# One of four shared-expert windows runs behind the routed groups, and the routing is packed into the first two windows

**Trace summary.** The page is one execution under the profiler, slowest core; times in us unless marked ns, Lnnn a source line. Parts: engine busy times, 40 slices in busy tenths (PEclk is TensorE's granted clock), DMA queues, the critical chain, the costliest instruction groups (busy, mean ns, idle before and its releaser), DMA issues.

```text
span 1073.1 us, 16229 instructions
## 1 busy us (share of the span) xinstructions
PE 877.6 (82%) x6127; PEld 612.4 (57%) x6127; DVE 667.7 (62%) x1279; ACT 512.5 (48%) x657; POOL 207.8 (19%) x216
## 2 busy tenths in 40 slices
PE   5887999998999999999999999999992314625653
PEld 4434777775575676677667887777881312612212
DVE  6277458545546656656665666666542976766983
ACT  4523412234544545564456455556522996424651
POOL 5000010570011011012111111010111000546554
PEclk8899999999999999999999999999996555556665
DMA  9993005349466567657666777766555362024127
GB/s 332 355 370 142 1 1 197 147 176 310 145 195 197 186 181 212 213 173 224 203 203 201 235 239 243 241 216 205 179 195 155 118 204 104 1 89 147 40 72 202
DMA packets 136509, 194.41 MB, mean 181 GB/s; under 512 B 10108, under 2 KB 86012, under 8 KB 136173
## 3 DMA queue, kind: packets, MB, share of 16 engines
q1 hardware_dynamic: 124267, 162.95, 45.7%
q0 software_dynamic: 11184, 30.09, 10.5%
q10 hardware_dynamic: 978, 0.30, 0.1%
HBM read 145.63 MB, written 47.69 MB: 180 GB/s over the span
## 4 chain that ended last, share of the span: by engine, by line
PE 53%; DVE 18%; DMA 10%; ACT 8%; issue 7%; POOL 3%; SPq 1%; DVEq 0%; ACTq 0%; POOLq 0%
PE ps L1884 29%; PE ps L1894 14%; DMA xbs<-xs_rows 4%; ACT wbuf L826 3%; DVE wbuf L1292 3%; DMA area<-n_L_ffn_shared_up_w_dram 2%; PE ps L1904 2%; PE ps L1874 2%; PE ps L1806 2%; POOL xg_rows L691 1%; DMA area<-og_rows,back 1%; DMA acc_rows<-xbs,slot 1%; DVE hbuf L1272 1%; PE ps L1778 1%; POOL area L715 1%
## 5 line engine op out<-in xcount | busy, mean ns | idle before, releaser
L1884 PE MATMUL ps<-area,wbuf 128*128 128x256 f16 (+11 forms) x3840 | 439.2, 276 | 1.1 <-ACT area L816 1.1
L1884 PEld LDWEIGHTS ps<-area,wbuf 128*128 128x128 f16 x3840 | 372.9, 98 | 59.9 <-issue 3.4
L1292 DVE SCALAR_TENSOR_TENSOR wbuf<-area,wbuf 128x2048 f16<-128x2048 f32 x96 | 217.3, 2290 | 110.8 <-ACT wbuf L826 110.8
L1894 PE MATMUL ps<-wbuf,area 128*128 128x512 f16 (+5 forms) x960 | 211.7, 380 | 0.2
L826 ACT ACTIVATE wbuf<-area 128x2048 f16<-128x2048 f32 x96 | 179.9, 1905 | 0.0
L636 POOL DMA_INDIRECT acc_rows<-xbs,slot x40 | 64.8, 1619 | 509.9 <-DVE xbs L1325 346.2
L1894 PEld LDWEIGHTS ps<-wbuf,area 128*128 128x128 f16 (+5 forms) x960 | 98.6, 104 | 104.0 <-DVE area L1281 1.7
L1272 DVE SCALAR_TENSOR_TENSOR hbuf<-ps,sil 128x512 f32<-128x512 f32 (+11 forms) x112 | 60.6, 541 | 76.0 <-PE ps L1884 75.9
L797 ACT ACTIVATE sil<-ps 128x512 f32<-128x512 f32 (+11 forms) x112 | 53.0, 473 | 91.3 <-PE ps L1884 91.3
L804 ACT CAST area<-hbuf 128x512 f16<-128x512 f32 (+5 forms) x48 | 28.6, 595 | 123.2 <-DVE hbuf L1272 123.2
L807 ACT CAST area<-hbuf 128x304 f16<-128x304 f32 (+5 forms) x64 | 27.6, 431 | 99.1 <-DVE hbuf L1272 99.1
(11 more groups left out here) (354 smaller groups left out, 951.4 us busy)
## 6 DMA issues: line engine op xcount, KB each, us to landing
area<-_L_ffn_gate_up_proj_dram SPq DMA_DIRECT2D x128, 512.0 KB, 4.5
area<-in_L_ffn_down_proj_dram SPq DMA_DIRECT2D x32, 1024.0 KB, 7.3
xs_rows<-area SPq DMA_DIRECT2D x1, 17192.5 KB, 50.2
area<-in_L_ffn_Wg_dram SPq DMA_DIRECT2D x8, 1024.0 KB, 5.8
xbs<-xs_rows SPq DMA_DIRECT2D x24, 264.5 KB, 9.0
area<-in_L_ffn_Wd_dram SPq DMA_DIRECT2D x8, 512.0 KB, 6.6
acc_rows<-rtb POOLq DMA_DIRECT2D x1, 2304.0 KB, 14.6
wbuf<-in_x_dram SPq DMA_DIRECT2D x4, 512.0 KB, 5.9
```

What stands on the lines that cost most here:

```text
L1292: dve.scalar_tensor_tensor(out=wbuf[:, at, 1, c * CH:(c + 1) * CH], in0=stage[:, n % NSTG, :], scalar=WSCALE, in1=wbuf[:, at, 0, c * CH:(c ...
L1884: last = pe.matmul(to[:, j * n:(j + 1) * n], wbuf[:, par, wh, n0:n0 + P], xT(at, n)[:, xh * CC + k, :], start=first, stop=(k == CC - 1 and ...
L1894: last = pe.matmul(to[0:m, :], hT(n)[:, kk, hh, b0:b0 + m], wbuf[:, par, wh, n0:n0 + C], start=(kk == 0 and hh == 0 and wh == 0), stop=(kk ...
```

**Starting point.**

| what | value |
|---|---|
| time, median of 3 | 1077.53 us (1069.5 to 1079.69) |
| profiled execution: time, span | 1074.81 us, 1073.1 us |
| TensorE busy, share of span | 877.6 us, 82% |
| VectorE, ScalarE, GpSimd busy | 667.7, 512.5, 207.8 us |
| ScalarE busy in 840 to 880 us | 40.00 of 40 us |
| TensorE busy in 820 to 840 us | 0.63 of 20 us, granted clock 0.50 |
| chain share of L1904 (down product of blocks of 64 rows or fewer, 8 blocks) | 2% |
| GpSimd's 32 scatters: first start, last start | 194.57 us, 237.82 us |

**Reference program.**

```python
probs = jax.nn.softmax(x @ router_weight, axis=-1)
top_vals, top_idx = jax.lax.top_k(probs, 4)
...
h = jax.nn.silu(gate) * up                    # for each of 16 experts
routed = jnp.einsum('te,eth->th', aff, expert_out)
sh = jax.nn.silu(x @ shared_gate_w) * (x @ shared_up_w)
shared = sh @ shared_down_w
return (routed + shared).reshape(B, S, H)
...
x = x + _L1_conv_ref(_ln_c(x), ...)           # needs every token's sum
# second layer's weights, per expert: round(w / mean(|w|)) clipped to -1..1
```

**Patch.** One shared window of the four moves behind the routed groups, as a window of its own with the shared weights loaded and converted a second time; its token rows (blocks 6 and 7) are parked in DRAM. The read-back of the accumulated rows, the sums and the statistics of six of eight token blocks stand in that window. Routing steps move earlier within the first two windows, the place count is made in window 0, and the prefix over tiles takes fewer operations. The first group's row transposes stand behind the last early window instead of within its down product. The branch for overflow rows stands ahead of the late window, on every engine. Down products of blocks of 32 rows or fewer use four parts of the array instead of two.

```diff
-    wide = [SWIN] * NSW + list(SIZES)
+    wide = [SWIN] * NEARLY + list(SIZES) + [SWIN] * NLATE     # 3, 16 groups, 1
+    R0, R1 = NEARLY, NEARLY + E0
...
+        def parts_of(m):
+            return 4 if m <= P // 4 else 2 if m <= P // 2 else 1
...
             def routing_0(at):
                 if at == 0:
                     route_softmax()
+                    route_more()
                 elif at == 1:
-                    route_more()
+                    route_same()
                 elif at == 2:
-                    route_same()
-                elif at == 3:
                     route_mask()
+                elif at == 4:
+                    route_counts()
+                    route_places()
+                    route_order()
             def routing_1(at):
                 if at == 0:
-                    route_counts()
-                    route_places()
+                    route_over()
                 elif at == 1:
-                    route_order()
+                    route_tables()
+                    route_rows_of()
                 elif at == 2:
-                    route_over()
+                    route_slots(range(K0))
                 elif at == 3:
-                    route_rows_of()
-                elif at == 4:
-                    route_slots(range(K0))
                     route_rows()
-                    route_tables()
                     route_done()
...
-            def router_last(at):
+            def router_work(at):
                 if at == 0:
                     last_logits()
-            def router_count(at):
-                if at == 0:
+                elif at == 3:
                     count_places()
...
-                        if w + 1 == NSW and b == 1 and kk in (1, 3, 5) and kk // 2 < len(blocks[NSW]):
-                            rows_T(NSW, kk // 2)
                     last.then_inc(s_down, 1)
+                if w + 1 == R0:
+                    for b in range(len(blocks[R0])):
+                        rows_T(R0, b)
...
+            def late_sums(at):
+                if at == 3:
+                    sums(0, 2)
+                    dve.wait_ge(s_comb, 1)
+                    stats(0, res[:, 0, :])
+                    stats(1, res[:, 1, :])
+                elif at == 4:
+                    sums(2, 4)
+                    sums(4, 8)
+                    dve.wait_ge(s_comb, 3)
+                    for i in range(2, NEARLY * SWIN // P):
+                        stats(i, res[:, i, :])
...
             dve.end_ifs()
+            window(R1, late_sums if NLATE == 1 else nothing)
...
             dve.sem_inc(s_over, 1)
-            for i in range(TT):
-                for j, (i0, _) in enumerate(SUMS):
-                    if i == i0:
-                        dve.wait_ge(s_stage[j], ...)
-                dve.tensor_tensor(res[:, i, :], res[:, i, :], gring[:, i, :], ALU.add).then_inc(s_comb, 1)
-                dve.wait_ge(s_comb, i + 1)
+            dve.wait_ge(s_shd, TT)
+            for i in range(NEARLY * SWIN // P, TT):
                 stats(i, res[:, i, :])
-                if i == 3:
-                    weight_scale(0)
+            weight_scale(0)
             weight_scale(1)
```

More of the change, by code:

```diff
@@ L320, in metaformer_kernel @@
         s_vw = sem("s_vw")
+        s_vrow = sem("s_vrow")
+        s_vact = sem("s_vact")
+        s_vdve = sem("s_vdve")
+        s_vpe = sem("s_vpe")
+        s_vost = sem("s_vost")
+        s_late = sem("s_late")
         s_comb = sem("s_comb")
@@ L407, in chunk_landed, with routed, group, token_block @@
             return sum(32 if m % NPC < 4 else 16 for m in range(n % NSTG, n + 1, NSTG))
+        s_acc = s_stage
+        ACC0 = [chunk_landed(GROUPS * NPC - 1 - (GROUPS * NPC - 1 - j) % NSTG) for j in range(3)]
         def slots_used(w, b):
-            return sum(len(blocks[v]) > b for v in range(NSW, w + 1))
+            return sum(len(blocks[v]) > b for v in range(R0, w + 1))
+        def parts_of(m):
+            return 4 if m <= P // 4 else 2 if m <= P // 2 else 1
         def halves_before(w):
-            return sum(blocks[v][-1][1] <= P // 2 for v in range(NSW, w))
+            return sum(parts_of(blocks[v][-1][1]) - 1 for v in range(R0, w))
+        def routed(w):
+            return R0 <= w < R1
+        def group(w):
+            return 0 if w < R0 else min(w, R1) - R0 + 1
+        def token_block(w, b):
+            return (w if w < R0 else w - E0) * (SWIN // P) + b
+        partial = [rtb[:, :], xbf_t[:, 3136:3136 + C], xbf_t[:, 3136 + C:3136 + 2 * C]]
         def slot_before(w, b):
-            last = max((v for v in range(NSW, w) if len(blocks[v]) > b), default=None)
-            return None if last is None else block0[last] + b + 1 - block0[NSW]
+            last = max((v for v in range(R0, w) if len(blocks[v]) > b), default=None)
+            return None if last is None else block0[last] + b + 1 - block0[R0]
         block = ctx.enter_context(nc.Block())
@@ L489, in _ @@
                          zrow.bitcast(I32).unsqueeze(1).to_broadcast([P, XROWS // P, XW // 2])).then_inc(s_zx, 16)
+            for b in range(NLATE * SWIN // P):
+                i = R0 * (SWIN // P) + b
+                sp.wait_ge(s_xhi, i + 1)
+                sp.wait_ge(s_xlo, i + 1)
+                sp.dma_start(late_dram[b * P:(b + 1) * P, 0:C], xbs[:, i, 0:2 * C].bitcast(I32)).then_inc(s_late, 16)
             sp.wait_ge(s_ord, 1)
-            for w in range(NSW, NWIN):
-                r = w - NSW
-                e = sp.value_load(ordi[0:1, r:r + 1], min_val=0, max_val=E0 - 1)
+            for w in range(R0, R1 + 1):
+                if routed(w):
+                    r = w - R0
+                    e = sp.value_load(ordi[0:1, r:r + 1], min_val=0, max_val=E0 - 1)
                 for c in range(NPC):
-                    n = NPC * (r + 1) + c
+                    n = NPC * group(w) + c
                     if c == 5:
                         for b, (b0, m) in enumerate(blocks[w]):
-                            if r == 0:
+                            if w == R0:
                                 sp.wait_ge(s_scat, 16 * TT * K0)
+                                sp.wait_ge(s_late, 16 * NLATE * SWIN // P)
                             elif slot_before(w, b) is not None:
-                                sp.wait_ge(s_xtr, block0[NSW] + slot_before(w, b))
+                                sp.wait_ge(s_xtr, block0[R0] + slot_before(w, b))
                                 sp.wait_ge(s_slot, slot_before(w, b))
-                            sp.dma_start(xs[0:m, b, :].bitcast(I32),
-                                         xs_dram[BASES[r] + b0:BASES[r] + b0 + m, :]).then_inc(s_xsl[b], 16)
+                            if routed(w):
+                                sp.dma_start(xs[0:m, b, :].bitcast(I32),
+                                             xs_dram[BASES[r] + b0:BASES[r] + b0 + m, :]).then_inc(s_xsl[b], 16)
+                            else:
+                                sp.dma_start(xs[0:m, b, 0:2 * C].bitcast(I32), late_dram[b0:b0 + m, 0:C])\
+                                    .then_inc(s_xsl[b], 16)
                     if n - NSTG < NPC:
@@ L509, in _ @@
                         sp.wait_ge(s_lo, n - NSTG - NPC + 1)
-                    load_chunk(stage[:, n % NSTG, :], s_stage[n % NSTG], e, c)
+                    if routed(w):
+                        load_chunk(stage[:, n % NSTG, :], s_stage[n % NSTG], e, c)
+                    else:
+                        load_shared(n, c)
             nov = sp.value_load(ntile[0:1, 0:1], min_val=0, max_val=MAXOV)
@@ L522, in _ @@
                     sp.end_ifs()
-            sp.end_ifs()
-            for m in range(E1 + 1):
[L526 to L531, removed]
+                sp.wait_ge(s_vend, nov + 1)
+                for c in range(NPC):
+                    load_shared_piece(vst[:, c, :], s_vw, c)
+                sp.wait_ge(s_vdve, nov * VDVE + NPC)
+                sp.sem_inc(s_adding, 1)
+            sp.end_ifs()
+            for w in range(R1 + 1, NWIN):
+                for b, (b0, m) in enumerate(blocks[w]):
+                    sp.wait_ge(s_xtr, block0[R0] + slot_before(w, b))
+                    r0 = (w - R1) * SWIN + b0
+                    sp.dma_start(xs[0:m, b, 0:2 * C].bitcast(I32), late_dram[r0:r0 + m, 0:C]).then_inc(s_xsl[b], 16)
+            sp.wait_ge(s_vend, 1)
+            for j, (i0, i1) in enumerate(SUMS):
+                sp.dma_start(gring[:, i0:i1, :], acc_dram[i0 * P:i1 * P, :].rearrange("(t p) n -> p t n", p=P))\
+                    .then_inc(s_acc[j], 16)
+            for m in range(E1 + 1):
                 if m < 3:
-                    sp.wait_ge(s_lo, E0 * NPC)
+                    sp.wait_ge(s_lo, (GROUPS - 1) * NPC)
                 elif m == 3:
@@ L628, in _ @@
                                             xbs[:, i, :].bitcast(I32), None).then_inc(s_scat, 16)
-            for w in range(NSW, NWIN):
+            for w in range(R0, R1):
```

(110 more changed lines are left out.)

193 lines of the change are left out of this document (101 added, 92 removed).

**Forecast.** TensorE was taken to set the pace to the last group, and ScalarE's weight work waits for the flag behind the last window. Sum: 1077.5 - 0 + 4, about 1081 us; 1068 to 1091 in 8 of 10 cases.

**After the run.** Slower: a run takes 1.7% more time than it did.

The changed kernel took 1094.83 us (median of 4 runs, 1092.59 to 1096.4) against 1076.88 us before, a ratio of 1.017 (95% interval 1.0132 to 1.0208). Timed again on another chip it took 1087.42 us against 1073.47, a ratio of 1.0124 (1.0088 to 1.0159). So it is slower by 1.2 to 1.7%, 14 to 18 us. In the profile of the first of these two timings the stage ahead of the windows took 4.6 us longer than in that of the second, with the same code (VectorE's first hidden rows at 127.9 and at 123.3 us; mean granted clock in 90 to 120 us 0.79 and 0.89).

A forecast was written before the change was run, and what follows sets the result against it.

The forecast's parts named there:

- The groups start 7 us earlier: Start of the routed groups: packing VectorE's routing steps ends that chain an estimated 5 to 9 us earlier, groups about 7.
- 51.2 were forecast: Ahead of the groups: 51.2 us from finished destinations to first loaded rows, a chain that does not shrink.
- TensorE waits some 20 us ahead of the groups: Between the early windows and the routed groups: TensorE stands waiting some 20 us for the groups to start.
- Four-part products save 5 us: Down products in the groups: four-part products for four of eight blocks save an estimated 5 us.
- The groups end at 794 instead of 806: End of the last routed group on TensorE: near 794, against products ending at 806.0 us before.
- The branch costs 5 us ahead of the late window: Overflow branch, now ahead of the late window: costs about 5 us, judged by 5.7 us in the old profile.
- TensorE ends near 831 and the flag comes at 832: Behind the groups: with 32.4 us of late window TensorE ends near 831; the flag releasing ScalarE comes near 832.
- From the first rounding to the sigmoid ScalarE needs 70 us that do not shrink: ScalarE's weight work behind the flag: 70 us to the sigmoid; first rounding at about 838, 5 us later than before.
- VectorE's normalisation starts at the old time: VectorE behind the late window: its normalisation starts at about the same time as before the change.

**Why the prediction was wrong.**

The forecast was 1081 us, most likely no change beyond 1%; measured were 1094.8 us, and 1087.4 us on a second chip, each 14 to 18 us above the kernel before. The main cause: the moved window left its old place empty instead of letting the groups start there, and it lengthened what stands behind the groups. The scatter of the rows still ran when the third window ended, TensorE sat idle for 20.2 us, and so the first group started at 249.6 to 254.2 us against 250.6 before, while the tail from the last group to the sigmoid grew from 91.5 to 109.3 us. With only the window put back in front, and the old seam with it, the kernel took 1076.6 us, as before; with half of the scatter left out of the changed kernel the idle time went, the first group started at 230.6 us, and it took 1073.0 us.

The forecast named this mechanism and sized the idle time right. What failed is the gain that it set against it. By its own figures the groups ended 12 us earlier (794 instead of 806) and the tail grew by some 17 us (to 908 for the sigmoid, which stood at 902.7); measured were 2.1 us and 17.8 us. Step by step, beside the execution of the changed kernel whose early stage took as long as the one before (first hidden rows at 123.3 us, before at 122.8):

- The groups start 7 us earlier, since the packed routing ends 5 to 9 us earlier: **this step failed.** They started 1.0 us earlier. The routing's end came only 2.7 us closer to the first hidden rows. The estimate of 5 to 9 us named no rows. Not seen was that VectorE idles (3.8 and 4.6 us) where the next routing step stands, in its program, behind hidden rows that TensorE has yet to make, and that the place count stalls TensorE for 3.1 us in window 0, so that window 1's first hidden rows come 40.7 us behind those of window 0, before 35.5. From the destinations to the first rows it was 52 us; 51.2 were forecast, right.
- TensorE waits some 20 us ahead of the groups: 20.2 and 20.3 us. Right.
- Four-part products save 5 us: each of the four blocks fell from 2.76 to 1.47 us, 5.2 us in all. But the stretch from the first group's start to the last one's end fell from 560.5 to 559.4 us only. So the saving did not arrive as a shorter stretch: **this term failed too**. 2.4 us went into the last group, whose gate and up products now hold the transposes of the late window's rows and a wait for them (20.2 us, before 17.8). Where the rest went stays open. The restart at a low clock does not explain it: with half of the scatter left out there was none, and the stretch was 560.0 us. Nor is 1.1 us a firm figure: two other kernels with the same code in that stretch (ScalarE's chain shortened, the late window's products cut) had 557.2 and 554.7 us. With the window back in front it was 553.0 us.
- The groups end at 794 instead of 806: a misread row. The 5.19 us of the down product that ended at 806.0 are the first of the last group's two blocks; the second ended at 811.1. The changed kernel's groups ended at 809.0. Of the 15 us between, 6 are the start, 5 the row, 4 the stretch.
- The branch costs 5 us ahead of the late window: 0.6 us. The 5.7 us that it was taken from were the same second block. So one block was missed in one place and charged in another, 5 us each time; that the two cancel in the sum is luck.
- TensorE ends near 831 and the flag comes at 832: it ended at 841.1, 10 us late by the start (6) and the stretch (4). The flag came at 843.3, behind VectorE's sums and statistics of six blocks. These and the drain ahead of them hold it nearly as long as TensorE does: with two thirds of the late window's products left out, the distance from the last group to the flag fell from 34.3 to 27.6 us only.
- From the first rounding to the sigmoid ScalarE needs 70 us that do not shrink: 69.0 us. Right, but it is not ScalarE alone. With 12 us of its work left out the tail fell by 4.7 us only, and the sigmoid then waited for VectorE.
- VectorE's normalisation starts at the old time: it started 10.9 us later (842.1, and now 853.0), because the last two blocks' statistics now wait for the late window (they were done 7.1 us later) and because, in VectorE's program, the normalisation now waits behind them for the first two weight sums, which ScalarE starts only at the flag (waits of 0.7 and 2.5 us). This is why the shorter ScalarE chain helped so little.

The Trainium skill's page "Perfetto Trace Analysis", section "Optimization Strategy", says that interleaving regimes in which different engines are the busiest one may improve the time. The traces agree as far as the seam goes: TensorE was busy for 0.63 of 20 us there before, and the window did fill that. They also show what the move needed besides: that the place which it left could be used.

**What to carry to other kernels.**

Work that is moved from one place to another gains time at the place that it leaves, and only if the next thing can start there; find what releases that next thing, and if it is a chain that the moved work had been hiding (here 52 us from the last routing step to the loaded rows, behind two windows), shorten the chain first. At the place where the work arrives, look at what stands behind it in program order on every engine: a flag raised behind the new work holds back engines that have nothing to do with it. Read the end of a stage from its last instruction on every path, not from the row of the chain that happens to be the last of its line.

**What the hardware showed beyond that.**

Column tiling of the small down products paid almost in full in the products themselves. TensorE's timelines of 24 products of one block of 16 rows, before (two parts) and after (four parts):

```profile
485.70 2.76 PE L1904 MATMUL ps<-wbuf,area 128*16 128x512 f16 x24
```

```profile
486.95 1.47 PE L1990 MATMUL ps<-wbuf,area 128*16 128x512 f16 x24
```

That is a factor of 1.88. The Trainium skill's page "TensorEngine Tiling (Array Packing)", section "Theoretical Speedup", gives up to 2 times for a dimension of at most 64 and up to 4 times for one of at most 32; the trace agrees, at 1.88 of the 2 between them.

The idle time cost a little more than itself. Behind it eight transposes took 1.03 us; without the wait, with half of the scatter left out, they took 0.61 us. From the first transpose to the first group's products it was 5.6 us behind the wait and 4.6 us without it:

```profile
248.62 1.03 PE L1959 MATMUL ps<-ident,xbs 128*128 128x128 f16 x8 [20.22 <-DMA xbs<-xs_rows]
250.85 1.01 PE L1959 MATMUL ps<-ident,xbs 128*128 128x128 f16 x8 [1.19 <-ACT area L860]
```

The Trainium skill's page "TensorE: Matmul & The Clock Gate", Part 1, gives two levels, 1.2 GHz for an idle engine and 2.4 GHz for a busy one. The rows agree: the granted clock was 1.00 (2.4 GHz) up to the wait, 0.50 (1.2 GHz) in 248 to 250 us, right behind it, and 0.70 on average over the 16 us that begin with the restart.

GpSimd worked on the scatter's 32 transfers one behind the other, 47 us in all: most took 0.97 us each with 0.30 us between them, and four took 2.5 us.

```profile
204.87 0.97 POOL L672 DMA_INDIRECT xs_rows<-xbs,dest  x1 [0.30 <-issue]
206.15 2.54 POOL L672 DMA_INDIRECT xs_rows<-xbs,dest  x1 [0.30 <-issue]
```

Why four of them take 2.5 us (three before the change) stays open.
